# Moving the first pair's search list earlier by two tiles in a two-pass resampling kernel

### What does this kernel compute?

```python
center = einsum('nchw,oc->nohw', x, w_center)          # x: (4, 64, 400, 400) f32
step   = relu(einsum('nchw,oc->nohw', x, w_step))
prob   = sigmoid(einsum('nchw,oc->nohw', x, w_prob))
offset = center * step                                 # a row and a column offset per pixel
th, tw = min(round(gh + offset0), 399), min(round(gw + offset1), 399)
tgt    = mod(th * 400 + tw, 160000)
sample = grid.at[tgt].set(grid)                        # scatter: the last writer of a target wins
sampled = bilinear(x, sample)                          # gather of pixels, 64 channels each
proped = sampled * prob + x * (1 - prob)
return x * prob + proped * (1 - prob)
```

### Which lines change?

Entries of pair 0's list are reached in earlier tiles of pair 1, most by two, a few by one, three or four; the static second `near_round` is taken from behind the last two searches' counts and put between the last two searches; and pair 1's first product load moves from tile 20 to tile 18. No operation is added or removed.

```diff
             def late_list(t):            # SyncE
-                if t == 20:
+                if t == 18:
                     load_group(1, 0)
...
                 if t == 1:               # SyncE, early_drain
                     load_group(0, GROUPS)
+                if t == 10:
+                    store_steps(0, GROUPS - 1, N_MAIN)
                 if t == 12:
-                    store_steps(0, GROUPS - 1, N_MAIN)
-                if t == 14:
+                    store_steps(0, GROUPS, N_TAIL)
                     load_windows(0, GROUPS - 2, N_MAIN)
-                if t == 15:
-                    store_steps(0, GROUPS, N_TAIL)
-                if t == 18:
+                if t == 16:
                     store_best(0, GROUPS - 2, N_MAIN)
                     load_windows(0, GROUPS - 1, N_MAIN)
-                if t == 22:
+                if t == 20:
                     store_best(0, GROUPS - 1, N_MAIN)
                     load_windows(0, GROUPS, N_TAIL)
-                if t == 24:
+                if t == 22:
                     store_best(0, GROUPS, N_TAIL)
...
                 parts, nears = targets(0), near(0)   # VectorE, early_drain
-                if t == 9:
+                if t == 7:
                     parts[2](GROUPS - 1, N_MAIN)
-                if t == 11:
+                if t == 8:
                     parts[3](GROUPS - 1, N_MAIN)
-                if t == 13:
+                if t == 10:
                     parts[0](GROUPS, N_TAIL)
                     parts[1](GROUPS, N_TAIL)
-                if t == 14:
+                if t == 11:
                     parts[2](GROUPS, N_TAIL)
                     parts[3](GROUPS, N_TAIL)
                     far_counts(0)
+                if t == 13:
+                    nears[0](GROUPS - 2, N_MAIN)
+                if t == 14:
+                    nears[1](GROUPS - 2, N_MAIN)
                 if t == 16:
-                    nears[0](GROUPS - 2, N_MAIN)
-                    nears[1](GROUPS - 2, N_MAIN)
-                if t == 17:
                     set_far_rounds(0)
                     far_items(0)
-                if t == 20:
+                if t == 18:
                     nears[0](GROUPS - 1, N_MAIN)
                     nears[1](GROUPS - 1, N_MAIN)
-                if t == 23:
+                if t == 19:
+                    near_round(0, 1, 1, *SLICES[1])
+                if t == 20:
                     nears[0](GROUPS, N_TAIL)
                     nears[1](GROUPS, N_TAIL)
                     near_counts(0)
-                    near_round(0, 1, 1, *SLICES[1])
-                if t == 24:
+                if t == 22:
                     set_near_rounds(0)
                     near_items(0)
```

### Where does the old version spend its time?

The page is one execution under the profiler, slowest core; times in us unless marked ns, Lnnn a source line. Parts: engine busy times, 40 slices in busy tenths (PEclk is TensorE's granted clock), DMA queues, the critical chain, the costliest instruction groups (busy, mean ns, idle before and its releaser), DMA issues.

```text
span 2208.6 us, 27373 instructions
## 1 busy us (share of the span) xinstructions
PE 1779.0 (81%) x9000; PEld 1064.6 (48%) x9000; DVE 1680.9 (76%) x2564; ACT 1307.8 (59%) x1674; POOL 340.4 (15%) x307
## 2 busy tenths in 40 slices
PE   6989899988895988932788887888878888888886
PEld 3555455545553544521445545554545454454443
DVE  4443652554654785679999889999989999999998
ACT  5866666668664655622465555666556655665564
POOL 0000000020001435311555555300000000000000
PEclk9999999999998999966999999999999999999999
DMA  7999999999999999984899999999999999999996
GB/s 292 386 384 408 399 388 397 403 375 396 373 378 322 350 379 386 399 295 135 337 424 424 425 425 426 425 430 430 428 419 429 429 428 429 429 430 430 429 428 269
DMA packets 168839, 859.78 MB, mean 389 GB/s; under 512 B 40017, under 2 KB 76658, under 8 KB 117532
## 3 DMA queue, kind: packets, MB, share of 16 engines
q1 hardware_dynamic: 144636, 683.91, 77.5%
q10 hardware_dynamic: 14400, 163.85, 17.4%
q0 software_dynamic: 9696, 10.68, 1.5%
HBM read 513.07 MB, written 348.45 MB: 390 GB/s over the span
## 4 chain that ended last, share of the span: by engine, by line
DMA 36%; PE 26%; DVE 21%; issue 8%; SPq 6%; ACT 2%; DVEq 0%; ACTq 0%; POOLq 0%
DMA fbuf<-sampled_rows 20%; DMA ring<-x 13%; PE ps_a L733 6%; PE ps_b L740 6%; DVE obuf L1430 5%; PE ps_a L704 5%; DVE obuf L1422 4%; PE ps_b L674 3%; PE ps_a L684 3%; SPq L441 2%; DVE first_only L1430 2%; PE ps_b L704 2%; DVE first_only L1422 2%; PE ps_b L684 2%; DMA steps<-obuf 1%
## 5 line engine op out<-in xcount | busy, mean ns | idle before, releaser
L835 ACT ACTIVATE zbuf<-ps_b 128x800 f32<-128x800 f32 x400 | 329.1, 823 | 503.9 <-PE ps_b L740 495.9
L740 PE MATMUL ps_b<-ring,w_gt 128*128 128x400 f32 x1600 | 600.5, 523 | 5.7 <-ACT zbuf L835 5.5
L733 PE MATMUL ps_a<-ident,fbuf 128*128 128x128 f32 x2500 | 374.7, 292 | 282.1 <-DMA fbuf<-sampled_rows 138.9
L733 PEld LDWEIGHTS ps_a<-ident,fbuf 128*128 128x128 f32 x2500 | 284.3, 147 | 406.3 <-DVE obuf L1422 222.2
L740 PEld LDWEIGHTS ps_b<-ring,w_gt 128*128 128x128 f32 x1600 | 301.9, 199 | 252.6 <-ACT zbuf L835 87.3
L838 ACT ACTIVATE zbuf<-zbuf,mhalf 128x800 f32<-128x800 f32 x400 | 385.1, 963 | 13.0
L1422 DVE TENSOR_TENSOR obuf<-ps_a,ring 128x640 f32<-128x640 f32 x335 | 263.6, 820 | 43.2 <-PE ps_a L733 27.9
L813 ACT COPY fbuf<-ps_a 128x1024 f32<-128x1024 f32 x200 | 199.4, 1015 | 120.2 <-PE ps_a L704 120.2
L704 PE MATMUL ps_a<-first_only,mix 128*128 128x512 f32 x532 | 256.2, 615 | 10.4 <-ACT first_only L773 9.8
L1430 DVE SCALAR_TENSOR_TENSOR obuf<-zbuf,obuf 128x3200 f32<-128x3200 f32 x67 | 234.1, 3494 | 6.8
L1433 DVE TENSOR_TENSOR obuf<-ring,obuf 128x3200 f32<-128x3200 f32 x67 | 233.9, 3492 | 2.3
(11 more groups left out here) (193 smaller groups left out, 1658.2 us busy)
## 6 DMA issues: line engine op xcount, KB each, us to landing
ring<-x SPq DMA_DIRECT2D x200, 1600.0 KB, 16.8
fbuf<-sampled_rows SPq DMA_DIRECT2D x100, 1600.0 KB, 24.1
sampled_rows<-fbuf SPq DMA_DIRECT2D x100, 1536.0 KB, 8.3
out<-obuf ACTq DMA_DIRECT2D x67, 1600.0 KB
out<-first_only ACTq DMA_DIRECT2D x33, 1600.0 KB, 11.7
products<-first_only SPq DMA_DIRECT2D x384, 25.0 KB
first_only<-products SPq DMA_DIRECT2D x48, 200.0 KB
sampled_rows<-fbuf SPq DMA_DIRECT2D x100, 64.0 KB, 9.4
```

Of the source, the lines that this page charges most:

```text
L733: mm = pe.transpose(flat[:, r * P:(r + 1) * P], sampled[:, j * PART + r, :], ident[:, :])
L740: mm = pe.matmul(ps_b[:, (j % 2) * 2 + h, 0:W], w_gt[:, :], f[:, j * HALF + h, :], start=True, stop=True)
L835: nc.scalar.activation(rows, ps_b[:, (j % 2) * 2:(j % 2) * 2 + HALF, 0:W], ACT.Sigmoid).then_inc(s_sg, 1)
```

### How long did it take before?

| what | value |
|---|---|
| median of 3 runs | 2205.99 us (2205.47 to 2210.94) |
| profiled execution, its own time | 2210.12 us |
| its span in the trace | 2208.6 us |
| mean granted TensorE clock | 0.944 of full speed |
| PE / DVE / ACT / POOL busy | 1779.0 / 1680.9 / 1307.8 / 340.4 us |
| moved by DMA | 859.78 MB, mean 389 GB/s |
| chain that ended last | DMA 36%, PE 26%, DVE 21%, issue 8%, SPq 6% |

### Faster or slower?

The kernel needs nearly the same time, 0.37% less.

The changed kernel took 2199.01 us (median of 6 runs, 2198.66 to 2205.65) against 2206.15 us of the kernel before in the same comparison (median of 6, 2204.63 to 2210.94). The ratio is 0.9963 with a 95% interval of 0.9953 to 0.9974: 7.1 us faster. The profiled executions lie further apart, 2210.12 and 2199.35 us, because that of the kernel before was 4 us above its median. 3 us of the distance between them were there before any moved entry was reached: the load issued in pair 1's tile 2 left at 482.45 us before and at 479.47 us after. In the five experiments' traces that load left 0.2 us later to 2.8 us sooner than before, so a shift of this size belongs to the single execution.

What follows compares the result with a forecast made beforehand. The first pass was taken as DMA-bound, except from 700 to 740 us, where the engines idle 10.4 us; less 2 us for costs, 8 us gained. Predicted 2198 us, 2192 to 2206 in 8 cases of 10.

Steps and rivals of the forecast that it cites:

- the 10.4 us in which the DMA engines idled: First pass, 700 to 740 us: DMA share 0.74, so 0.26 x 40 = 10.4 us idle, the most the change can return.
- PE's wait: 700 to 740 us: PE busy 23.3 us instead of 32 to 35; the return was priced by DMA idle time, 10.4 us.
- The end of the list: Pair 0's list, before VectorE's tile 25: ends about 701 us, 14 us sooner, about when tile 25 wants VectorE.
- The far items: Pair 0's list on VectorE: end one tile sooner, near 644 us instead of some 652; a search of about 9 us follows.
- The static round's new place: End of pair 0's list: the static round no longer hides 6 us of the counts' 18 us round trip, which costs nothing.
- GpSimd's earlier start: GpSimd on pair 0: starts earlier too, but nothing waits for it there.
- 2 us were set aside: SyncE's wait in tile 20 and 9 us more search in tiles 13 and 14: 2 us taken off for both.
- the strongest way to the other side: Tiles 7 to 14: moved entries stall resampled tiles 2 to 3 us each, SyncE holds up loads; 10 us lost, 2208 us.
- the sum: Whole kernel: 10.4 us of DMA idle returned less 2 us of costs, given as 8 us gained.

Runs made afterwards that it cites:

- The two other kernels with the early entries: Changed kernel with entries from the tail windows on put back: 2210.46 us; changed kernel with static round and pair 1's first products load put back: 2198.28 us.
- the three without them: Kernel before with VectorE's counts wait taken away (2199.29 us), with tail windows in tile 21 (2199.80 us), or with both (2193.94 us).
- the early entries alone: Changed kernel with its entries from the tail windows on put back; targets, windows and searches up to tile 18 stay early: 2210.46 us, ratio 1.0009.

### Why was the prediction right?

The main cause is shown: in the kernel before, VectorE sat in pair 0's list until 715 us while tile 25 of pair 1 needed it, PE waited 20.2 us, and the DMA engines, which bound the first pass, ran dry for 10 to 11 us of the stretch from 700 to 740 us (share 0.74). The changed kernel begins tile 25 on VectorE at 698 us, PE does not wait, the DMA share of that stretch is 1.02, and the kernel is faster by 7.1 us (ratio 0.9963, 0.9953 to 0.9974). With only VectorE's wait for the counts taken away from the kernel before, and nothing moved, the time was 2199.29 us against 2208.69; with only the entries ahead of the tail windows moved it was 2210.46 us.

Point by point:

- The prediction took the 10.4 us in which the DMA engines idled as the most that the change can return. The change returned 7.1 us, but as a bound the figure was too low. It measures the hole against a share of 1.00, while the full engines show 1.02 or 1.03 in these rows; against 1.02 the hole is 0.28 x 40 = 11.2 us. The kernel that gained most, with the counts not waited for and the tail windows one tile sooner and nothing else moved, gained 13.2 us by its medians (2193.94 against 2207.16 us; ratio 0.9926 to 0.9953, so 10.4 to 16.3 us). Each of its two edits alone gained 9 us by the medians; together they gave 13, not 18.
- PE's wait was not the price, as forecast. With 12.2 us of it left (the counts not waited for) the DMA share was 0.97, and with 7.2 us left it was 0.99: against 1.02 that is 2.0 and 1.2 us lost. Taking the wait from 20.2 to 12.2 us closed 9.2 us of the hole and gained 9.4 us of time. So some 10 us of PE's 20.2 were covered by transfers issued before the wait. The Trainium skill, page "DMA: Bandwidth & Descriptors", section "Anatomy of one DMA — SWDGE (gpsimd) path", says that a semaphore wait happens on the issuing sequencer and that the DMA engines just consume their queues; the 0.97 beside a wait of 12.2 us agrees.
- The end of the list was forecast for 701 us and came at 698. Its terms: windows issued at 653 (measured 653.55), landed 12 us later (10.0 to VectorE's start at 663.57), search and counts 6 us (5.7), the round trip 18 us (17.5, from 669.22 to 686.68), the items 11.6 us (11.4).
- The far items were forecast one tile sooner, near 644 us as an end; they were 7.6 us sooner (642.90 instead of 650.45 at their last wait). The likely reason is less the tile number than the order: VectorE has nothing of its own to do in tiles 16 to 24 and runs its entries through as soon as their data is there, so what counted was that one search of some 9 us had left the front of that stretch. No run tested this by itself.
- The static round's new place was said to cost nothing, and it neither costs nor gains: put back behind the counts, together with pair 1's first load of products, the kernel took 2198.28 us. It fills the wait for the windows or the wait for the counts.
- GpSimd's earlier start (688.94 instead of 705.92 us) was said to be waited for by nothing. With it back at 704.24 us the gain was the same.
- 2 us were set aside for the entries that now fall on tiles that need VectorE, tiles 13 and 14, and for SyncE's wait in tile 20. This term was too small in the traces, and the place was another. From 514 to 566 us the changed kernel's loads fall from 3.5 us ahead of the kernel before to 3.4 us behind it, 6.9 us in all. Here are SyncE's loads of x at both ends, first in the kernel before, then in the changed one:

```profile
518.23 1.26 SPq L432 DMA_DIRECT2D ring<-x  x1
...
562.05 1.29 SPq L432 DMA_DIRECT2D ring<-x  x1
```

```profile
514.76 1.50 SPq L432 DMA_DIRECT2D ring<-x  x1
...
565.45 1.38 SPq L432 DMA_DIRECT2D ring<-x  x1
```

  The two other kernels with the early entries lose 6.7 and 6.3 us there, the three without them 0.5 us or less. So a part of what the prediction named as the strongest way to the other side did happen. Not all of it reaches the end: the early entries alone cost 1.8 us of the median (ratio 1.0009, 1.0000 to 1.0018). PE waits for VectorE longest where `sort_out`, the last part of `targets` (9.8 us), moved to tile 8:

```profile
553.96 0.47 PE L683 MATMUL ps_a<-ident,ring 128*128 128x128 f32 x1 [5.48 <-DVE rest L899]
...
580.29 0.44 PE L683 MATMUL ps_a<-ident,ring 128*128 128x128 f32 x2 [1.07 <-DVE rest L899]
...
590.51 0.33 PE L683 MATMUL ps_a<-ident,zbuf 128*128 128x128 f32 x1 [2.16 <-DVE rest L899]
```

  These are the changed kernel's waits of PE for resampled rows from 530 to 600 us, 8.7 us in all. The kernel before has two there, 5.7 us in all:

```profile
551.95 0.33 PE L684 MATMUL ps_a<-ident,ring 128*128 128x128 f32 x1 [1.77 <-DVE rest L900]
...
579.69 0.44 PE L684 MATMUL ps_a<-ident,ring 128*128 128x128 f32 x2 [3.88 <-DVE rest L900]
```

- What the prediction did not see is how little of the change was needed. It spread the gain over the whole chain; in fact SyncE's tile for the tail windows is the one moved entry that the gain needs. With only that moved from tile 22 to 21 the kernel took 2199.80 us against 2208.69, ratio 0.9956. With the entries ahead of it moved but not that, nothing was gained, because VectorE then waited 26.2 us for the windows instead of 18.5. Nothing shows the early entries to be worth anything beside an earlier tail window: the fastest kernel is without them, and a kernel with only them early and the tail windows in tile 21 was not run.

So the forecast of 2198 us was right in mechanism: the hole in the DMA engines' work and not PE's wait was the price. That it came within 1 us is partly luck. The hole was worth more than the 10.4 us of the sum (11.2 us by its share, 13.2 us by the best kernel), and the early entries cost more than 2 us on the way (6.9 us of the loads' lead, of which not all reached the end); the two errors have opposite signs.

### What carries over to other kernels?

When a side list holds up an engine of a DMA-bound loop, price it by the idle share of the DMA engines in that stretch, not by the longest wait: here 20.2 us of PE's wait cost about 11 us, and 12.2 us cost about 2. Take as full the share that the full engines show, here 1.02, and not 1. Then look for the one entry whose place is fixed by a tile number while its inputs are ready. Here moving that entry by one tile did as much as moving the whole list, and moving only the entries ahead of it lengthened the wait for it. The Trainium skill, page "DMA: Bandwidth & Descriptors", section "Rules for kernel authors", advises to issue a DMA early and to wait on its semaphore late; this case agrees for the early issue, with the tail windows issued 3.6 us sooner for 9 us of the end.

### What did the runs show of the hardware?

A small transfer was slower where the DMA engines were full. The same 1 KB of counts (128x2 f32), written to HBM by GpSimd, held it up 10.5 us in the first pass at a DMA share of 1.01, and 3.2 us in the drain, where the share of the stretch is 0.53. GpSimd's timeline and the drain's stretch in the kernel before:

```profile
697.00 0.51 POOL L1498 DMA_DIRECT2D moved<-all_counts  x1 [10.52 <-DMA all_counts<-counts]
...
1033.19 0.51 POOL L1498 DMA_DIRECT2D moved<-all_counts  x1 [3.22 <-DMA all_counts<-counts]
```

```profile
1020.00:1060.00 40.00, 17.28 (x70) 12.52 (x71) 34.33 (x95) 6.86 (x8) 13.79 (x16) 0.65 0.53 179
```

The six other traces have waits of 8.7 to 11.2 us in the first pass and of 3.0 to 3.6 us in the drain. That the full engines are the reason is the likely reading; no run changed the share alone. So a number that must go through HBM and back before a loop may go on takes some 18 us here (685.21 to 703.45 us), and not waiting for it on VectorE gained 9 us.
